# A conditioned linear-attention and Mamba pair on eight cores: a ring of eleven scan buffers in place of seven

### Which function is being tuned?

```python
# layer 0, per batch row (T=512, D=512, 8 heads)
xn = ln(x); q = softmax(xn @ Wq + bq, per head); k = softmax(xn @ Wk + bk + mask, over time); v = (xn @ Wv + bv) * mask
y = q @ (k^T v) per head
x = x + silu(ln(y) * (1 + scale) + shift) @ W_out + b_out        # scale, shift from silu(cond) @ W_emb
# layer 1 (DI=1024 channels, N=16 states)
shift, scale, gate = split(silu(c) @ ada_w.T + ada_b)
xn = ln(x) * (1 + scale) + shift
x_in, z = split(xn @ in_proj_w.T)
u = silu(causal_conv4(x_in) + conv_b)
dt_r, B, C = split(u @ x_proj_w.T);  dt = softplus(dt_r @ dt_proj_w.T + dt_proj_b);  A = -exp(A_log)
for t in range(T):                                                # for every channel and state
    h = h * exp(dt[t] * A) + (dt[t] * u[t]) * B[t];   y[t] = sum_n h * C[t]
y = (y + u * D_param) * silu(z)
out = x + gate * (y @ out_proj_w.T)
```

### What was edited?

The ring `work` has eleven buffers. The four new ones lie where w_out was (the front of w_emb's place), and w_out is loaded into w_inz's place once all z products are computed. These are put a tile sooner (tiles 1 to 3), and the folds of w_out begin in tile 4. In the list of broadcast pieces the piece of B for unit 0 (used from tile 1 on) comes ahead of the last piece of C. ScalarE computes the decay of the first turned unit ahead of the gate's evacuation and the spread of dt u.

```diff
--- before.py
+++ after.py
@@ -33,7 +33,7 @@
     UN = N // NU
     NG = 8
     GN = N // NG
-    WR = 7
+    WR = 11
     SLOTS = 2
     DTS = 3
     TURNED = (1, 4, 6)
@@ -116,7 +116,7 @@
 
         eqT, v_sb, y_sb = tiled(place("wk", TD), DT), tiled(place("wq", TD), TT), tiled(place("wv", TD), TT)
         ek, sT, xh, xmT = tiled(place("xn", TD), TT), tiled(place("ekT", TD), DT), tiled(place("q", TD), TT), tiled(place("xnT", TD), DT)
-        w_out = tiled(place("w_emb", CT * D), CT)
+        w_out = tiled(place("w_inz", CT * D), CT)
         w_dt = place("w_emb", DI, CT * D)[0:R]
         W2 = CT * D + DI
         w_xp = tiled(place("w_emb", CT * XP, W2), CT)
@@ -136,7 +136,8 @@
         b_diag = [place("w_ada", TT * NU * P, ND * NU * T + p * TT * NU * P).rearrange("p (b n t) -> p b n t", b=TT, n=NU) for p in range(NP_)]
         uy = tiled(place("xn", CT * T), CT)
         work = [tiled(a, NU) for a in [place("w_gate", NU * T, w * NU * T) for w in range(5)]
-                + [place("w_emb", NU * T, W2 + 2 * T + w * NU * T) for w in range(2)]]
+                + [place("w_emb", NU * T, W2 + 2 * T + w * NU * T) for w in range(2)]
+                + [place("w_emb", NU * T, w * NU * T) for w in range(4)]]
         assert len(work) == WR
         yT_sb, dtu_sb = place("bq", T), place("bv", T)
         dt, xd = tiled(place("ekT", DTS * T), DTS), place("att", T)
@@ -180,7 +181,7 @@
 
 
         FIRST = ["P", "D1", "T0", "Z0", "Z1"]
-        LONG = [[], ["Z2"], ["Z3"], ["Z4", "Z5"], ["Z6", "Z7"], ["A0", "A1"], ["A2", "A3"], ["M2", "M3"]]
+        LONG = [[], ["Z2", "Z3"], ["Z4", "Z5"], ["Z6", "Z7"], [], ["A0", "A1"], ["A2", "A3"], ["M2", "M3"]]
         Y_AT, T_AT, D_AT, LAST_O = 4, 6, 7, ["B0", "B1"]
 
         def short(c):
@@ -239,7 +240,7 @@
         EVACUATE_Z_AT, ADD_O_AT = (4, 6), (3, 5)
         EVACUATE_Y_AT = 4
         FINISH_AT, GATE_Y_AT = [6] * (CT - 2) + [5], [7] * (CT - 2) + [5]
-        FOLDS = {(1, 1): [0], (2, 1): [1], (3, 1): [2], (4, 1): [3], (5, 1): [4], (5, 5): [5], (6, 1): [6], (6, 5): [7]}
+        FOLDS = {(4, 2): [0], (4, 4): [1], (4, 5): [2], (4, 7): [3], (5, 5): [4], (6, 1): [5], (6, 5): [6], (7, 1): [7]}
         COPY_DTU_AT = 4
         LATE_O_AT = (6, 7)
 
@@ -295,11 +296,12 @@
             later = ON_DVE[1:]
             urgent = [("C", 0), ("B", later[0]), ("B", later[1]), ("C", 1), ("C", 2)]
             others = [pg for i, k in enumerate(later[2:]) for pg in (("B", k), ("C", 3 + i))]
-            for part, g in urgent + others + [("C", g) for g in range(1 + len(later), NG)] + [("B", 0)]:
+            for part, g in urgent + others + [("C", g) for g in range(1 + len(later), NG - 1)] + [("B", 0), ("C", NG - 1)]:
                 bc, to, first, s = (b_bc, ON_DVE.index(g), 0, b_in) if part == "B" else (c_bc, g, N, c_in)
                 sp_.dma_start(bc[:, to * GN:(to + 1) * GN, :],
                               bc_rows[:, (first + g * GN) * T:(first + (g + 1) * GN) * T].to_broadcast([P, GN * T])).then_inc(s[g], 16)
-            sp_.wait_ge(S["in_mm"], CT)
+            for j in range(CT):
+                sp_.wait_ge(*is_filled(f"Z{j}"))
             sp_.dma_start(w_out, by_rows(d["w_out"], CT)).then_inc(S["wout_in"], 16)
 
 
@@ -734,11 +736,11 @@
                         decay_of_turned(u)
                     if u == 0:
                         evacuate("T0", dtuT[:, 0, :])
+                        decay_of_turned(TURNED[0])
                         act.wait_ge(S["gate_mm"], 1)
                         act.activation(gate_bc, gate_bank, ACT.Identity).then_inc(S["gate_sb"], 1)
                         act.wait_ge(S["gate_sb"], 1)
                         spread_dtu(0)
-                        decay_of_turned(TURNED[0])
                     if k == UN - 1 and c < CT - 1:
                         spread_dtu(c + 1)
                         evacuate(f"T{c + 1}", dtuT[:, (c + 1) % 2, :])
```

### What did one profiled run look like?

The page is one execution under the profiler, slowest core; times in us unless marked ns, Lnnn a source line. Parts: engine busy times, 40 slices in busy tenths (PEclk is TensorE's granted clock), DMA queues, the critical chain, the costliest instruction groups (busy, mean ns, idle before and its releaser), DMA issues.

```text
span 362.1 us, 4443 instructions; the slowest of 8 cores (355.7 to 362.1 us)
## 1 busy us (share of the span) xinstructions
PE 302.2 (83%) x1614; PEld 225.0 (62%) x1614; DVE 305.3 (84%) x314; ACT 190.3 (53%) x356; POOL 234.6 (65%) x136
## 2 busy tenths in 40 slices
PE   6999689695989969873977977997979979959796
PEld 2888469542778415372766776675757656758652
DVE  5769876699659946796989999799999899999966
ACT  3633683650235325668545759755689365454400
POOL 2294622295100003976789999989999899999650
PEclk9999969999999967999699898999998999998999
DMA  8995997930000008998000000000000000000003
GB/s 200 314 311 202 324 338 262 268 161 0 2 0 3 0 7 190 210 272 314 2 2 0 0 2 0 3 0 0 3 0 0 2 0 2 0 2 0 2 1 116
DMA packets 6199, 31.80 MB, mean 88 GB/s; under 512 B 705, under 2 KB 833, under 8 KB 4130
## 3 DMA queue, kind: packets, MB, share of 16 engines
q1 hardware_dynamic: 6032, 31.39, 28.8%
q10 hardware_dynamic: 146, 0.13, 0.1%
HBM read 30.40 MB, written 1.11 MB: 87 GB/s over the span
## 4 chain that ended last, share of the span: by engine, by line
PE 42%; DVE 31%; DMA 14%; issue 7%; ACT 3%; SPq 2%; POOL 0%; DVEq 0%
DVE arena L992 15%; PE bankA L523 11%; PE bankB L538 7%; DMA arena<-bc_d 7%; DMA w_inx<-in_w_inx 6%; DVE arena L913 5%; PE bankB L457 5%; PE bankB L372 4%; DVE arena L939 3%; DVE arena L792 3%; PE bankB L510 2%; SPq L300 2%; PE bankA L331 2%; PE bankB L361 2%; PE bankB L454 1%
## 5 line engine op out<-in xcount | busy, mean ns | idle before, releaser
L1099 POOL TENSOR_TENSOR arena<-arena 128x1024 f32<-128x1024 f32 x63 | 148.3, 2363 | 20.9 <-DVE arena L992 19.8
L992 DVE TENSOR_TENSOR_SCAN arena<-bankA,arena 128x1024 f32<-128x1024 f32 x40 | 91.0, 2275 | 1.5 <-ACT bankA L707 1.1
L523 PE MATMUL bankA<-arena 128*128 128x128 f32 x384 | 53.6, 298 | 30.1 <-DVE arena L992 29.4
L523 PEld LDWEIGHTS bankA<-arena 128*128 128x128 f32 x384 | 50.1, 209 | 40.1 <-issue 39.2
L707 ACT ACTIVATE bankA<-arena,neg_a 128x511 f32<-128x511 f32 x80 | 51.7, 678 | 37.6 <-DVE arena L992 37.6
L538 PEld LDWEIGHTS bankB<-ident,arena 128*128 128x128 f32 x496 | 60.2, 148 | 11.1 <-issue 10.6
L538 PE MATMUL bankB<-ident,arena 128*128 128x128 f32 x496 | 66.1, 282 | 0.0
L992 DVE TENSOR_TENSOR_SCAN arena<-decay,bankA 128x1024 f32<-128x1024 f32 x24 | 54.6, 2276 | 2.1 <-ACT decay L707 2.1
L939 DVE TENSOR_TENSOR arena<-bankB,arena 128x1024 f32<-128x1024 f32 x39 | 47.0, 1204 | 9.3 <-PE bankB L538 6.1
L707 ACT ACTIVATE decay<-arena,neg_a 128x511 f32<-128x511 f32 x48 | 31.9, 711 | 23.1 <-DVE arena L992 20.4
L792 DVE SCALAR_TENSOR_TENSOR arena<-arena 128x1024 f32<-128x1024 f32 x20 | 36.1, 1826 | 3.4 <-issue 3.3
(11 more groups left out here) (159 smaller groups left out, 483.8 us busy)
## 6 DMA issues: line engine op xcount, KB each, us to landing
arena<-bc_d SPq DMA_DIRECT2D x13, 512.0 KB, 15.8
arena<-in_w_emb SPq DMA_DIRECT2D x4, 1024.0 KB, 22.1
arena<-in_w_ada SPq DMA_DIRECT2D x4, 1024.0 KB, 33.2
w_inx<-in_w_inx SPq DMA_DIRECT2D x1, 2048.0 KB, 22.0
arena<-in_w_gate SPq DMA_DIRECT2D x1, 2048.0 KB, 10.9
w_inz<-in_w_inz SPq DMA_DIRECT2D x1, 2048.0 KB, 16.6
arena<-in_w_out SPq DMA_DIRECT2D x1, 2048.0 KB, 28.9
arena<-in_x SPq DMA_DIRECT2D x4, 256.0 KB, 4.9
```

The source lines that it names most:

```text
L523: mm = pe.matmul(slot[u % SLOTS][:, n, t * P:(t + 1) * P], dtuT[:, c % 2, t * P:(t + 1) * P], b_diag[p][:, t, n, :], start=True, stop=True)
L992: dve.tensor_tensor_scan(flat(work[u % WR]), flat(decay_of), flat(put_in), 0.0, ALU.mult, ALU.add).then_inc(S["scanned"], 1)
L1099: pool.tensor_tensor(work[u % WR], work[u % WR], c_bc[:, NU * k:NU * (k + 1), :], ALU.mult).then_inc(S["hc_done"], 1)
```

### How long did it take before?

| | us |
|---|---|
| median of 3 runs | 366.47 |
| lowest and highest run | 366.25, 369.93 |
| the profiled execution's own time | 363.88 |
| span of its slowest core (core 3) | 362.1 |
| spans of all cores | 355.7 to 362.1 |

### Faster or slower?

New time over old: 0.9926, so faster.

The changed kernel took 363.62 us (median of 20 runs, 360.85 to 373.64) against 366.5 us of the kernel before, a ratio of 0.9926 (95% interval 0.9898 to 0.9955): 2.9 us faster, where 5.5 us had been forecast. Its profiled execution took 365.24 us, with spans of 354.1 to 363.5 us.

A forecast was written before the change was run, and what follows sets the result against it. VectorE was taken to set the pace in the scan stage, about 140 to 340 us. Gains of 2.2 (transfer) + 4.5 (ring) - 1.2 (folds) = 5.5 us of 366.5 gave 361.0 us, range 357.5 to 366.0.

The forecast's parts named there:

- the price of the sooner z products beside the ring: Turned scans, tiles 1 and 2: another half z product (1.72 us) ahead of their matmuls; counted gain 4.5 of 6.1 us.
- The ring term: VectorE's B products waiting on TensorE's reductions, tiles 1, 2, 3 and 5: eleven buffers gain about 4.5 of 6.1 us.
- Both terms of the sum: Gains of 4.5 us from VectorE's ring waits and 2.2 us from the late B piece at tile 0's end.
- The late transfer: End of tile 0, 3.2 us wait for a B transfer: it lands 1.9 to 3 us sooner, taken as 2.2 us.
- The folds: Tile 4 on GpSimd: four folds of 1.28 us crowd in, two ahead of its copy of dtu; 1.2 us charged.
- The early decay: Turned decay moved forward shortens a 2 us wait at 143 us, but the late transfer hides it: 0.

### Why the gain was half of the forecast

**The main cause of the gain is the longer ring, and the main cause of its small size is what the ring had to be paid with.** With only the ring cut back from eleven to seven buffers, cores with a mean clock of 0.925 or more spanned 359.0 us in place of the changed kernel's 353.4 us: the ring is worth 5.6 +- 0.7 us. The z products put a tile sooner, which free the place of w_inz for w_out and so w_out's place for the four buffers, cost 2.4 +- 0.6 us when tried alone in the kernel before. That leaves 3.2 us (standard error 0.9, from two chips) of a whole of 3.8 +- 0.6 (357.2 to 353.4 us on one chip). The cost of the sooner z products beside a ring of eleven was not measured by itself; the traces show where it falls.

**The step that failed: the price of the sooner z products beside the ring.** The prediction took the 6.1 us in which VectorE's B products wait for TensorE's reductions and counted 4.5 of them as gain, with 0.7 us for tile 1 and 0.3 us for tile 2. The waits did vanish, on every core. But VectorE's next turned scan needs a product that TensorE makes between the same jobs, and each further half z product (1.72 us at full clock) ahead of it makes that product late. The prediction knew of this and sized it too small. On core 0, at equal mean clock in both profiles, 5.8 us of the old wait went and 2.6 us of new waits came, 1.99 us ahead of scan 12 and 0.58 us ahead of scan 14, each with one z half ahead of its product that was not there before. On the mean of the eight cores 4.9 us went and waits of turned scans in tiles 1 to 3 grew from 0.5 to 2.7 us. In tile 1 alone the new waits are 2.1 us and the old ones were 1.2 us, so that scans 8 to 20 took 38.3 us where they had taken 37.5, in place of getting 1.0 us shorter. The clock does not explain it: on the two cores with no stretch at 0.81 of the changed kernel with its folds moved these scans took 38.4 and 38.5 us, on the six such cores of the kernel before 36.8 to 38.2. That the z products do this is shown by the kernel before with nothing but their order changed: its scans 8 to 20 took 40.1 us, and 37.8 us on the same chip with the old order of jobs. The ring term should have been about 3 us: 3.2 on core 0 (5.8 - 2.6), 2.8 on the mean of the cores (4.9 less 2.1 of growth), and 3.2 again from the two experiments.

**Waits read off the slowest core.** The page shows the slowest of eight cores. It had 6.1 us of ring waits and 3.2 us of transfer wait; the means over the cores were 4.9 and 1.8 us. The core that is slowest is so in part because its waits are long, and after the change another core is slowest for another reason (the clock of 0.81 in its last part). Both terms of the sum were set from the worst core.

**The late transfer.** The prediction gave 2.2 us to moving the piece of B one place ahead, with w_out no longer behind it. The mean wait went from 1.8 to 0.6 us. The exchange by itself does not do it: tried alone in the kernel before, it left waits of 0.8 to 4.3 us and a ratio of 0.9991 (0.9917 to 1.0065). In the kernel before the piece of B landed 24.21 us after its issue at 143.66 us. w_out, issued at 144.16 us behind it, landed after 28.9 us, about 5 us later than B, while its 2 MB took 7.6 us to land on the same core of the changed kernel, where they move alone. So part of w_out had most likely moved while B was still awaited. The Trainium skill, "DMA: Bandwidth & Descriptors", section "Queues, rings and completion order", says that one DMA is split over up to 16 rings and that completion is not first in, first out per issuing engine. The landings here came in order of issue; what the trace shows is that the two transfers overlapped. That w_out's absence cured the wait follows from the changed kernel beside the exchange alone, and was not tried by itself. How much of this reaches the time depends on the clock. Where tile 0 ran without the stretch at 0.81, it took 27.9 to 29.4 us with the new order of transfers (six cores of the changed kernel with its ring cut to seven or its folds moved, mean 28.3), against 28.2 to 31.6 us in two profiles of the kernel before (ten cores, mean 30.3): 2.0 us, about the term. The changed kernel's own profile had all eight cores at 0.81 until 170 us; there two turned scans of tile 0 waited for TensorE's product, 1.6 to 5.6 us and 1.0 us, and tile 0 took 30.8 us on the mean, against 31.6 us on four cores of the kernel before at that clock: only 0.9 us.

**The folds.** The 1.2 us charged for folds of w_out ahead of the copy of dt u is what each core of the changed kernel waits for the spread in tile 4, but the match is in part luck. One fold of 1.27 us stands between the product and the copy there, and with 0.6 us of slack it would cost 0.7 us, two folds 1.9 us; with the same folds and a ring of seven the wait was 0.6 us on seven of the eight cores. With no fold right ahead of the copy the wait in tile 4 was gone, but GpSimd stayed behind by its four folds, 25.6 to 26.0 us for scans 44 to 52 against 24.9 to 25.3, and only 0.4 +- 0.6 us was left as gain.

**The early decay.** Counted as nothing. At like clock (no stretch at 0.81 in tile 0) the wait ahead of the second scan went from 1.9 to 2.4 us on the decay to 1.7 to 2.0 us on TensorE's product, and the wait on the decay ahead of the fourth scan from 1.15 to 1.34 us, so little or nothing was gained. It was not tried alone.

**What stays open.** The timed comparison gave 0.9926 (0.9898 to 0.9955), another chip 0.9787 (0.9701 to 0.9874) for the same kernel. Cores with a mean clock of 0.925 or more put the gain at 3.8 us, 1.1%, between them. In the 20 timed runs of the changed kernel no core had a mean clock over 0.90, and 28 of its 160 core records lay under 0.868 with a mean span of 364.6 us, against 358.1 us for the others. Of the kernel before in that series only the profiled execution has its clocks on record, and there six of eight cores had 0.929 or more. So how much of the difference between the two ratios is clock cannot be said.

### What carries over to other kernels?

A longer ring removes only the waits of those who write to it: ask at once which operand the next step needs, and what stands ahead of it on the engine that makes it. Price what makes room for the buffers as its own term, beside the wait that they remove. Read waits from several cores before you sum them, since the page shows the slowest one; and when a transfer is late, look for what is queued behind it as well as ahead of it.

### What did the hardware show?

Granted clock by core, from the changed kernel's profile, in the first and last stretch of cores 0 and 2 (busy us of each engine with its instructions; the clock is the third number from the end):

```profile
core 0: us, PE busy (x) PEld busy (x) DVE busy (x) ACT busy (x) POOL busy (x), PEclk, DMA share, GB/s
18.00:170.00 152.00, 143.50 (x612) 106.37 (x611) 120.48 (x176) 75.01 (x167) 69.33 (x42) 0.79 0.51 157
...
306.00:370.00 64.00, 37.94 (x213) 27.29 (x212) 42.22 (x36) 15.34 (x26) 32.73 (x17) 0.96 0.05 17
...
core 2: us, PE busy (x) PEld busy (x) DVE busy (x) ACT busy (x) POOL busy (x), PEclk, DMA share, GB/s
18.00:170.00 152.00, 137.82 (x589) 100.82 (x587) 116.33 (x173) 71.92 (x164) 65.73 (x41) 0.80 0.53 156
...
306.00:370.00 64.00, 51.23 (x253) 37.56 (x251) 46.61 (x38) 16.52 (x28) 36.79 (x19) 0.80 0.05 17
```

There is a clock of 0.81 between the two levels of 1.2 and 2.4 GHz: core 0 was granted 0.81 throughout from 110 to 130 us, and 1.00 from 180 to 190 us. It came in long stretches and in pairs of neighbouring cores (0 and 1, 2 and 3, and so on), while the other pair of the same die kept its clock: in the last stretch here cores 2, 3, 6 and 7 had it (0.80 each), and cores 0, 1, 4 and 5 did not (0.93 to 0.96). The Trainium skill, "TensorE: Matmul & The Clock Gate", section "Seeing it yourself", describes a peak-current limiter that takes a whole die to 13/16 of the clock; the level agrees (0.81), the reach does not, and the measurement decides: here it was pairs. Whether that limiter is what acted here, no run shows.

What it costs depends on what TensorE does in that stretch. Up to about 170 us on the changed kernel's core 0 it cost little: tile 0 took 29.4 us, some 1 us more than on cores of its versions without it (28.3 us on the mean), and the core was the first to end, after 354.1 us. In the last part, which is a chain of TensorE's products, it cost 3.9 us. The chain of waits of core 0 and of core 2 at the end of the changed kernel, the same four pieces:

```profile
342.38 0.86 PE bankB L512 x2
343.24 1.72 PE bankA L543 x4
344.95 1.72 PE bankB L512 x4
...
347.53 2.58 PE bankB L512 x6
```

```profile
349.77 1.05 PE bankB L512 x2
350.82 2.10 PE bankA L543 x4
352.93 2.10 PE bankB L512 x4
...
356.07 3.15 PE bankB L512 x6
```

Each piece takes 1.22 times as long on core 2 (2.10 against 1.72, 3.15 against 2.58), and from the start of the last scan to the end of the last addition core 2 took 18.6 us against 14.7.
